# Per-head second moments of the keys: full products against upper blocks in two column groups

## The diff under test

`sums` computes, of each symmetric 128 x 128 block, only the rows 0 to 63 with all columns and the rows 64 to 127 with columns 64 to 127. Heads 0 to 3 go to output partitions 0 to 63 (one half of the array's columns) and heads 4 to 7 to partitions 64 to 127 (the other half). The sums of t use the ratios as weights and X as the moving side, four matmuls in one go after tile 3. Sums 1 now stands directly behind sums 0, ahead of projection 2. The banks are copied to a packed tile `tri`, GpSimd halves the blocks on the diagonal, four DMAs place the parts into `a_all`, and in the query stage `mirror` transposes each head's block and VectorE adds the transpose to it.

```diff
@@ sums
-                xr = X[:, t, :]
-                mm(PS[:, 5, :], xr, Y[:, j, 0:512], t == 0, t == KT - 1)
-                ins = mm(PS[:, 6, :], xr, Y[:, j, 512:1024], t == 0, t == KT - 1)
-                if j == 1:
-                    pe.wait_ge(*at("kr", b * QUADS + c + 1))
-                    mm(PS[:, 7, 0:H + 1], X[:, t - 1, :], kr[:, c % 2, 0, :], c == 0, False)
-                if j >= 1:
-                    ins = mm(PS[:, 7, 0:H + 1], xr, kr[:, c % 2, j, :], False, t == KT - 1)
+                heads = Y[:, j, :].rearrange("p (h d) -> p h d", d=D)
+                for i, (bank, c0, _) in enumerate(BLOCKS):
+                    n = D - BLOCK * i
+                    for g in range(SIDES):
+                        ins = mm(PS[BLOCK * g:BLOCK * g + BLOCK, bank, c0:c0 + EACH * n]
+                                 .rearrange("p (h n) -> p h n", h=EACH), X[:, t, BLOCK * i:BLOCK * i + BLOCK],
+                                 heads[:, EACH * g:EACH * g + EACH, BLOCK * i:D],
+                                 t == 0 and c0 == 0, t == KT - 1)
+                if j == NQ - 1:
+                    pe.wait_ge(*at("kr", b * QUADS + c + 1))
+                    for k in range(NQ):
+                        r = BLOCK * (k % SIDES)
+                        ins = mm(PS[r:r + BLOCK, 6, T_COL:T_COL + P], kr[:, c % 2, k, :],
+                                 X[:, c * NQ + k, :], False, c == QUADS - 1)
                 ins.then_inc(mark("a_ps"), 1)
@@ step on TensorE
                 if prev:
                     sums(b, c - 1, 0)
+                    sums(b, c - 1, 1)
                 if cur:
                     project(b, c, 2)
                 if nxt:
                     turn_x(G0 + 1, c + 1)
-                if prev:
-                    sums(b, c - 1, 1)
                 if cur:
                     project(b, c, 3)
@@ ScalarE, end of a batch
-                    act.activation(a_all[:, bass.ds(b, 1), :].rearrange("p a n -> p (a n)"),
-                                   PS[:, 5:7, :].rearrange("p a n -> p (a n)"), ACT.Copy).then_inc(mark("a_ev"), 1)
+                    act.wait_ge(*at("a_in", b * (16 * SIDES * SIDES)))
+                    act.activation(tri[:, 0:T0 - T_COL], PS[:, 5, 0:T0 - T_COL], ACT.Copy)
+                    act.activation(tri[:, T0 - T_COL:T0 + P], PS[:, 6, 0:T_COL + P], ACT.Copy).then_inc(mark("a_ev"), 1)
@@ GpSimd
+            def halve_blocks(b):
+                pool.wait_ge(*at("a_ev", b + 1))
+                for i, (_, _, c0) in enumerate(BLOCKS):
+                    n = D - BLOCK * i
+                    part = tri[:, c0:c0 + EACH * n].rearrange("p (h n) -> p h n", h=EACH)[:, :, 0:BLOCK]
+                    pool.tensor_scalar(part, part, 0.5, None, ALU.mult)
+                pool.tensor_copy(t4[:, b, :], tri[:, T0:T0 + P]).then_inc(mark("tri"), 1)
@@ SyncE, place_blocks: 4 DMAs a batch
+                        sp.dma_start(a_all[BLOCK * i:BLOCK * i + BLOCK, bass.ds(b, 1), :]
+                                     .rearrange("p a (h d) -> p (a h) d", d=D)[:, EACH * g:EACH * g + EACH, BLOCK * i:D],
+                                     tri[BLOCK * g:BLOCK * g + BLOCK, c0:c0 + EACH * n]
+                                     .rearrange("p (h n) -> p h n", h=EACH)) \
@@ query stage: TensorE turns t once, and 2 halves a batch; VectorE adds each half
+            def mirror(k):
+                if k % 2 == 0:
+                    pe.wait_ge(*at("a_in", (k // 2 + 1) * (16 * SIDES * SIDES)))
+                if k >= 2:
+                    pe.wait_ge(*at("mirror", k - 1))
+                for n in range(4):
+                    ins = turn(PS[:, k % 2, n * P:(n + 1) * P],
+                               a_all[:, k // 2, (k % 2 * 4 + n) * D:(k % 2 * 4 + n + 1) * D])
+                ins.then_inc(mark("mirror_ps"), 1)
+            def mirrored(k):
+                dve.wait_ge(*at("mirror_ps", k + 1))
+                half = a_all[:, k // 2, k % 2 * 512:k % 2 * 512 + 512]
+                dve.tensor_tensor(half, half, PS[:, k % 2, :], ALU.add).then_inc(mark("mirror"), 1)
```

More of the change, by code:

```diff
@@ L50 @@
     "pool": {},
[1 row of a table removed]
+    "act": {"a_ev": 1, "a_in": 1, "k_norm": 1, "e0_T0": 1, "e0_T1": 1, "e0_h": 1},
     "dve": {"t_ev": 1, "k_ratio": 6, "y": 4, "e0_add0": 1, "e0_add1": 1, "e1_add0": 1, "e1_add1": 1, "e1_h": 1},
@@ L233, in perceiver_two_layers @@
         Y = view([NQ, H * D])
+        T0 = 768
+        tri = view([T0 + P])
+        t4 = view([B, P])
         kst = sb("kst", [P, NQ, 6])
@@ L242, in perceiver_two_layers @@
         kt2 = sb("kt2", [P, NQ, H])
-        kr = sb("kr", [P, 2, NQ, H + 1])
+        kr = sb("kr", [P, 2, NQ, 64])
         used[0] = 0
@@ L388, in stage @@
             return not (static(i) and i * 2 + p == E), not (static(i) and i * 2 + p == 0)
+        BLOCK = 64
+        SIDES = D // BLOCK
+        EACH = H // SIDES
+        BLOCKS = [(5, 0, 0), (6, 0, 512)]
+        T_COL = 256
         Z_BANKS = (2, 4, 5)
@@ L503, in _, with place_blocks @@
                         .then_inc(mark("w_all"), 16)
+            def place_blocks(b):
+                for i, (_, _, c0) in enumerate(BLOCKS):
[5 more added lines that the diff above has]
+                                     .rearrange("p (h n) -> p h n", h=EACH)) \
+                            .then_inc(mark("a_in"), 16)
             with sp.Fori(1, B) as b:
@@ L508, in _ @@
                     load_ctx(b, c)
+                sp.wait_ge(*at("tri", b))
+                place_blocks(b - 1)
             def load_mask(b):
@@ L516, in _ @@
             load_mask(1)
+            sp.wait_ge(*at("tri", B))
+            place_blocks(B - 1)
             sp.wait_ge(*at("kp_const"))
@@ L656, in rstd_of @@
                     .then_inc(mark(name + "_rstd"), 1)
+            def halve_blocks(b):
+                pool.wait_ge(*at("a_ev", b + 1))
+                for i, (_, _, c0) in enumerate(BLOCKS):
+                    n = D - BLOCK * i
+                    part = tri[:, c0:c0 + EACH * n].rearrange("p (h n) -> p h n", h=EACH)[:, :, 0:BLOCK]
+                    pool.tensor_scalar(part, part, 0.5, None, ALU.mult)
+                pool.tensor_copy(t4[:, b, :], tri[:, T0:T0 + P]).then_inc(mark("tri"), 1)
+            pool.memset(a_all[:, :, :], 0.0)
+            for b in range(B - 1):
+                halve_blocks(b)
             rstd_of("ln0")
             rstd_of("ln0b")
+            halve_blocks(B - 1)
             pool.wait_ge(*at("q_mean"))
@@ L1061, in ratio @@
                     dve.wait_ge(*at("msum", G0 + 1))
+                    if not (static(b) and G0 == 0):
+                        dve.wait_ge(*at("kr", G0))
                     m = msum[:, c % 2, :, :]
@@ L1125, in step @@
                     queries_scaled()
[L1126 to L1129, removed]
             norm_stats(0, 0)
@@ L1142, in _ @@
                               ALU.subtract).then_inc(mark("wbar_lo"), 1)
+            ch(dve.memset(kr[:, :, :, :], 0.0))
             ch(dve.memset(kr[:, :, :, H:H + 1], 1.0))
@@ L1146, in _ @@
             phase_a(dve, step, ch, QUADS * 4)
-            dve.wait_ge(*at("t_ev", B))
+            def mirrored(k):
+                dve.wait_ge(*at("mirror_ps", k + 1))
+                half = a_all[:, k // 2, k % 2 * 512:k % 2 * 512 + 512]
+                dve.tensor_tensor(half, half, PS[:, k % 2, :], ALU.add).then_inc(mark("mirror"), 1)
             dve.wait_ge(*at("rows_in", 16 * (NB - 2)))
@@ L1159, in _ @@
             ch(dve.tensor_tensor(q2[:, :], q1[:, :], qsum[:, :], ALU.mult))
+            dve.wait_ge(*at("t_ps"))
+            dve.tensor_reduce(out=t_all[:, :, :],
+                              in_=PS[:, 2, :].rearrange("p (b j h) -> p b h j", b=B, j=SIDES)[:, :, 0:H + 1, :],
+                              axis=AX.X, op=ALU.add).then_inc(mark("t_all"), 1)
+            mirrored(0)
+            mirrored(1)
             for b in range(B):
+                if b >= 2:
+                    mirrored(2 * b - 2)
+                    mirrored(2 * b - 1)
                 dve.wait_ge(*at("q_sq", b + 1))
@@ L1186, in _ @@
                               axis=AX.X, op=ALU.add).then_inc(mark("covsum"), 1)
+            dve.wait_ge(*at("t_all"))
             dve.tensor_reduce(out=meanx[:, 0:1], in_=xnT[:, :], axis=AX.X, op=ALU.add)
@@ L1197, in _ @@
                             PS[:, 3, 0:2 * H].rearrange("p (h a) -> p h a", a=2)).then_inc(mark("feats"), 1)
+            mirrored(6)
             dve.wait_ge(*at("h1_ps"))
@@ L1202, in _ @@
             dve.tensor_scalar(h8m[:, 1:2], h8m[:, 1:2], EPS, None, ALU.add).then_inc(mark("wp_var"), 1)
+            mirrored(7)
             dve.wait_ge(*at("wp_rstd"))
@@ L1582, in sums @@
                     pe.wait_ge(*at("a_ev", b))
-                    pe.wait_ge(*at("t_ev", b))
-                xr = X[:, t, :]
-                mm(PS[:, 5, :], xr, Y[:, j, 0:512], t == 0, t == KT - 1)
-                ins = mm(PS[:, 6, :], xr, Y[:, j, 512:1024], t == 0, t == KT - 1)
-                if j == 1:
```

(33 more changed lines are left out.)

## What the kernel has to compute

```python
f_q, f_k, f_v = proj(q), proj(k), proj(v)          # layer norm, then @ w_in.T: 8 heads of 128
cosine_sim = einsum('hqnd,hqmd->hqnm', f_q, f_k) / (qn[..., :, None] * kn[..., None, :])
k_ratio = 2.0 * minimum(k_var, 1.0) / (k_var + 1.0)
var_component = einsum('hqn,hqm->hqnm', q_ratio, k_ratio)
mixed = cw * cosine_sim + vw * cosine_sim * decorr_scale + ww * var_component
out = einsum('hqnm,hqmd->hqnd', mixed, f_v)        # f_v is f_k: keys and values are both ctx
```

## Baseline

| what | value |
|---|---|
| time, median of 3 | 834.06 us (832.31 to 834.67) |
| profiled execution | 832.07 us, its span 830.0 us |
| key stage | from about 20 us to 262 us of the span |
| query stage of this layer | about 262 us to 330 us |
| TensorE busy over the span | 725.2 us (87%) |
| VectorE, ScalarE, GpSimd busy | 542.5 (65%), 403.5 (49%), 70.6 us (9%) |
| mean granted TensorE clock | 0.933 of full speed |

### One profiled run, no edit

How to read it: one execution, slowest core, us unless ns; L and a number is a source line. 1 busy time by engine, 2 the same in 40 slices (tenths; PEclk the granted TensorE clock), 3 DMA queues, 4 the chain that set the end, 5 groups by cost and what they waited for, 6 DMA issues and landing times.

```text
span 830.0 us, 16478 instructions
## 1 busy us (share of the span) xinstructions
PE 725.2 (87%) x5904; PEld 490.4 (59%) x5904; DVE 542.5 (65%) x1512; ACT 403.5 (49%) x1391; POOL 70.6 (9%) x75
## 2 busy tenths in 40 slices
PE   3899999999988898659984899999999982749997
PEld 2666666666655668448872455555555552227886
DVE  5667677676754747562237789898889815465554
ACT  2766766667653450344431366666666652014331
POOL 3000000000000400020001111111111002300000
PEclk9999999999999999669995799999999995878999
DMA  5100000010104000507634035456183014001100
GB/s 169 48 13 27 13 16 22 13 63 0 36 18 51 1 1 2 202 6 160 137 53 101 1 39 80 91 78 78 53 114 42 3 38 115 0 26 51 52 25 13
DMA packets 34774, 42.56 MB, mean 51 GB/s; under 512 B 3723, under 2 KB 28694, under 8 KB 32406
## 3 DMA queue, kind: packets, MB, share of 16 engines
q1 hardware_dynamic: 34710, 41.71, 24.2%
HBM read 25.71 MB, written 0.26 MB: 31 GB/s over the span
## 4 chain that ended last, share of the span: by engine, by line
PE 78%; DVE 11%; issue 5%; ACT 4%; POOL 1%; DMA 1%; POOLq 0%; SPq 0%; DVEq 0%
PE banks L1544 73%; PE banks L1547 5%; ACT sb_maskT L766 1%; DVE sb_xn L997 1%; DVE sb_arena L1177 1%; POOL sb_rstd L655 1%; DVE sb_arena L457 1%; DVE sb_stats L984 1%; DMA sb_w<-in_L_xattn_w_in 1%; DVE sb_xn L1386 0%; POOL sb_arena L457 0%; PE banks L1759 0%; ACT sb_arena L740 0%; DVE sb_ctxT_lo L1257 0%; DVE sb_arena L1386 0%
## 5 line engine op out<-in xcount | busy, mean ns | idle before, releaser
L1544 PE MATMUL banks<-sb_kp 128*128 128x512 f32 (+1 forms) x704 | 175.7, 391 | 5.8 <-DVE sb_kp L1052 4.4
L922 ACT ACTIVATE sb_w<-banks 128x1024 f32<-128x1024 f32 x128 | 131.1, 1025 | 83.4 <-PE banks L1544 83.0
L1544 PE MATMUL banks<-sb_arena 128*128 128x512 f32 (+1 forms) x368 | 151.1, 545 | 17.8 <-DVE sb_arena L457 6.6
L766 ACT ACTIVATE sb_maskT<-banks 128x128 f32<-128x128 f32 x512 | 134.3, 330 | 45.8 <-PE banks L1544 44.4
L1544 PEld LDWEIGHTS banks<-sb_kp 128*128 128x128 f32 x704 | 121.7, 195 | 34.7 <-issue 7.4
L766 ACT ACTIVATION_READ_ACCUMULATOR sb_maskT<-banks 128x1 f32 x512 | 123.6, 262 | 0.0
L1386 DVE CUSTOM_DVE_ANT_0 sb_arena<-banks,sb_a_all 128x512 f32<-128x512 f32 x128 | 88.4, 691 | 24.2 <-PE banks L1544 24.2
L1544 PEld LDWEIGHTS banks<-sb_arena 128*128 128x128 f32 x368 | 63.0, 197 | 63.2 <-issue 52.9
L1386 DVE CUSTOM_DVE_ANT_0 sb_xn<-banks,sb_a_all 128x512 f32<-128x512 f32 x128 | 87.8, 686 | 0.0
L1544 PE MATMUL banks<-sb_w,sb_vaug 128*9 128x128 f32 x2048 | 80.4, 275 | 0.6 <-ACT sb_w L922 0.6
L1085 DVE TENSOR_TENSOR sb_arena<-sb_arena,sb_kw 128x1024 f32<-128x1024 f32 x64 | 77.9, 1221 | 0.0
(11 more groups left out here) (278 smaller groups left out, 1004.1 us busy)
## 6 DMA issues: line engine op xcount, KB each, us to landing
sb_kp<-sb_ctxT_hi SPq DMA_DIRECT2D x64, 128.0 KB, 4.3
sb_ctxT_hi<-in_ctx SPq DMA_DIRECT2D x16, 256.0 KB, 2.8
sb_arena<-in_ctx SPq DMA_DIRECT2D x16, 256.0 KB, 4.5
sb_w<-in_L_ffn_w SPq DMA_DIRECT2D x16, 256.0 KB, 3.9
sb_kp<-sb_ctxT_lo SPq DMA_DIRECT2D x32, 128.0 KB, 4.5
sb_w<-in_L_ffn_w SPq DMA_DIRECT2D x8, 512.0 KB, 3.4
sb_ctxT_lo<-in_mask_Bx1xSxS_ik SPq DMA_DIRECT2D x2, 1024.0 KB, 6.4
sb_ctxT_hi<-in_mask_Bx1xSxS_ik SPq DMA_DIRECT2D x2, 1024.0 KB, 6.7
```

What stands on the lines that cost most here:

```text
L766: ins = act.activation(sq[:, j % 2, h * D:(h + 1) * D], PS[:, 1 + 2 * (j % 2) + h // 4, h % 4 * D:(h % 4 + 1) * D], ACT.Square, accum_out= ...
L922: act.activation(pexp[:, t % 2, :], PS[:, 2 * (t % 2):2 * (t % 2) + 2, :] .rearrange("p a n -> p (a n)"), ACT.Exp, scale=float(D) ** -0.5) \
L1544: return pe.matmul(dst, lhsT, rhs, start=start, stop=stop, skip_group_check=True)
```

## Expected

The prediction took the loop through VectorE's Y of tile 1 to bound key steps at 14.3 to 14.7 us; key steps -2 to +5, last steps -2, query +3 to +4 and clock 3 us led to 838 us, range 826 to 853.

## On the chip

Run time went up by 0.93%.

| | before | after |
|---|---|---|
| time, median | 833.18 us (4 runs, 827.78 to 834.67) | 840.25 us (4 runs, 838.91 to 842.77) |
| ratio | | 1.0093, 95% interval 1.0062 to 1.0124 |
| span of the profiled execution | 830.0 us | 837.3 us |
| one steady key step | 14.62 us | 15.09 us |
| end of the last key sums | 262.1 us | 269.0 us |

A forecast was written before the change was run, and what follows sets the result against it.

The forecast's parts named there:

- The loop: Key steps: from the means through VectorE to Y of tile 1 and back through TensorE, 14.3 to 14.7 us against 14.4.
- Its first half: Key step, from the means through VectorE to Y of tile 1: 5.9 us.
- The way back: Key step, from Y of tile 1 back through TensorE (sums, projections, turn and means): 8.4 to 8.8 us.
- The step before: Key stage of the kernel before: a step of about 14.4 us in which TensorE has no gap.
- The saving: Key stage: three sums and the cheaper t save about 2 us of TensorE work a step, over 30 us in 16 steps.
- That both column groups run at once: Half-width products in the key stage: both column groups should run together, making them worth 0.43 us a tile.
- The query stage: Eight transposed halves of 0.43 us on TensorE and eight additions of 0.7 us on VectorE, partly in gaps: +3 to +4 us.
- The clock in the key steps: Waits of nearly 2 us may bring half clock in some steps: adds 0 to 12 us, counted as 3.
- the key steps: Key stage, the steps' change in time taken together: -2 to +5 us.
- The last step: End of the key stage, the last steps without projections: -2 us.
- The forecast total: Whole kernel: likeliest 838 us, range 826 to 853; chances faster 0.25, within 0.3% 0.2, slower 0.55.

## Looking back

### Why the prediction was right

**The main cause.** The kernel became slower because `sums` 1 was moved to directly behind `sums` 0 on TensorE, while VectorE has its operand, Y of tile 1, ready only 5.9 us after the means of the keys. In the old order a projection and a transpose group (1.4 and 0.4 us) filled this time. Now TensorE stood 1.71 us idle in every step and did that work after it, and the step grew from 14.62 to 15.09 us. The order alone, put into the old kernel, cost 24.3 us (833.4 to 857.7 us); with the old order and the rest of the change the kernel took 821.0 us; with the new order and VectorE making that operand first, 829.0 us.

**The loop, right in mechanism and short by 0.4 us.** The prediction said that almost nothing of the saving reaches the time, because a loop from the means through VectorE to Y of tile 1 and back through TensorE would take 14.3 to 14.7 us. Its first half was right: forecast 5.9 us, measured 5.97 us from the means to the start of sums 1. The way back was put at 8.4 to 8.8 us and took 9.12 us. It holds three passages between narrow and full-width work, at 0.1 us and more each (next paragraph), which the forecast put at nothing. The step before was put at 14.4 us, with the means at about 119.4 and at 133.86; they start at 119.24, and every steady step from start to start is 14.62 us. So the step grew by 0.47 us where the forecast mean was 0.1 us.

**The saving, mis-sized.** The prediction counted about 2 us of TensorE work a step, over 30 us in all. Its own terms do not give this: three sums at 0.43 us are 1.3 us, and the sums of t became only 0.1 to 0.2 us shorter (0.6 to 0.7 us before, 0.53 us after); it takes all four sums of a step to come near 2 us. With every wait taken away (order put back and the square root moved) a step was 13.53 us of TensorE alone: 1.09 us less than before. Full-width sums took 1.72 us a tile, and narrow ones 1.31 us each when two tiles stand in a row, as counted. But a single tile between two full-width pieces took 1.44 us, and the projections ahead of and behind narrow work grew, from 1.39 to 1.52 us and from 1.47 to 1.58 us. Each passage between full and half width costs 0.1 to 0.13 us, and that order has six of them in a step, about 0.7 us: four tiles at 0.41 us and 0.1 to 0.2 us for t, less these 0.7 us, is the 1.0 to 1.1 us that was left. That changing the tiling mode drains the array is what the Trainium skill says (TensorEngine Tiling (Array Packing), section Tiling Modes); the trace agrees in that every passage costs 0.1 to 0.13 us, but no run shows that draining is what takes this time.

**That both column groups run at once, right.** It was read from four-group matmuls of the attention. For 64-column groups the traces of the changed kernel show 1.31 us for a tile whose recorded passes would take 2.6 us one after another (four of 512 columns at 0.43 us and four of 256 columns at half of that).

**The query stage, right in work and wrong in the sum.** Forecast +3 to +4 us, measured +1.4 us. Without the mirrored halves the stage took 2.7 us less, close to what was counted. The difference is the clock: before, a stretch at half clock (granted clock 0.50 from 269 to 271 us) fell onto the query projections, and after it did not. That was luck for the new kernel, and no run set it on purpose. The windows of the kernel before (busy us and instructions of PE, PEld, DVE, ACT, POOL, then the granted clock, DMA share and GB/s):

```profile
265.00:270.00 5.00, 4.38 (x19) 2.78 (x20) 0.70 (x5) 1.39 (x4) 0.00 (x0) 0.83 0.00 0
270.00:275.00 5.00, 4.69 (x10) 1.70 (x8) 2.23 (x2) 4.01 (x5) 1.95 (x2) 0.83 0.00 0
```

and of the kernel after:

```profile
269.00:279.00 10.00, 8.78 (x52) 5.97 (x51) 1.47 (x9) 6.32 (x11) 2.50 (x4) 1.00 0.46 66
```

**The clock in the key steps, not confirmed.** The prediction set aside 3 us for waits of nearly 2 us that might lower TensorE's clock. In the steady steps, from 60 to 232 us, they never did. Near the end, where TensorE waits longest, the clock falls before and after alike. The changed kernel has one more fall, at 32 to 37 us, but the cause isn't the moved `sums`: it comes ahead of the first of them, behind a wait of 1.70 us for the first quads, and with the order put back the same matmuls are as long (5.50 us, against 3.92 us in the kernel before, where a wait of 1.73 us lowered nothing). The windows after:

```profile
30.00:60.00 30.00, 26.42 (x136) 16.38 (x138) 21.35 (x67) 19.43 (x139) 0.00 (x0) 0.94 0.06 18
60.00:100.00 40.00, 34.80 (x204) 21.18 (x202) 28.39 (x88) 25.96 (x183) 3.04 (x3) 1.00 0.04 9
...
200.00:232.00 32.00, 28.72 (x162) 17.64 (x162) 22.91 (x72) 21.28 (x149) 2.85 (x3) 1.00 0.16 46
...
250.00:254.00 4.00, 3.78 (x14) 1.26 (x16) 3.96 (x7) 0.00 (x0) 0.00 (x0) 0.67 0.00 0
```

**The last step, right.** The final sums without projections were forecast 2 us shorter. From the last quad's means to the end of the sums it is 22.8 us before and 20.7 us after.

**The sum.** By the two traces: key steps +8.2 us (first means to last means, 220.0 to 228.2 us), start +0.8 us, last steps -2.1 us, the turns and the query stage together +1.4 us, the rest of the kernel -1.0 us, which gives the +7.3 us of the spans. The forecast total was +4 us, though the middles of its own terms (+1.5 for the key steps, -2, +3.5 and 3 for the clock) add up to +6 us. It came out right in sign and near in size, and the nearness is in part luck: the loop was too small by 0.4 us in each of some 15 steps, and the reserve for the clock and 2 us of the query stage stood on the other side.

**Why the rest of the change gives only 12 us with the good order.** The larger part of the missing saving is the miscount above and the 0.7 us of passages in each step. Then a second loop comes up. With the old order of TensorE restored, ScalarE stood 3.3 us before a square root that waits for VectorE's statistics, ahead of the squares of tiles 2 and 3, and a step took 13.9 us on average. With the square root at the end of the step it took 13.53 us, all TensorE, though the time of the kernel, 819.8 us, could not be told from that with the order alone put back.

### What to carry to other kernels

When work on the busiest engine is made shorter, do not also move the consumer of another engine's result forward: look up in the timeline when its operand is ready, and keep the independent pieces between the two. The price of a wait in a pipelined loop is found by following the loop once around (signal, other engine, wait, back to the signal), not by adding busy times. When narrow products are mixed with full-width ones, count the passages between them, and put the narrow pieces in a row only where their operands are there.

### What the runs showed of the hardware

- A passage between full-width and two-column-group matmuls cost 0.1 to 0.13 us, also for the transposes: a group of four took 0.53 us ahead of narrow work and 0.43 us ahead of full-width work in the kernel before.
- Nearly the same wait was followed by a fall of TensorE's clock in one run and not in another. The last sums followed a wait of 2.07 us in the changed kernel and took 5.70 us at full clock (granted clock 1.00); in the run without the mirrored halves they followed a wait of 2.05 us and took 7.20 us, at 0.76 on average.
- A stage that nothing touched, from the transpose at about 680 us to the one at about 733 us (causal attention), took 53.3 us in the changed kernel with sums 1 put back and 56.6 us in the changed kernel with VectorE making Y of tile 1 earlier. Its granted clock was 0.76 and 0.71. The window of that stage in the first of the two:

```profile
680.00:733.00 53.00, 27.27 (x92) 12.36 (x92) 31.05 (x37) 4.92 (x7) 12.73 (x4) 0.76 0.10 27
```

and in the second:

```profile
684.00:741.00 57.00, 30.78 (x93) 13.65 (x94) 31.44 (x38) 4.92 (x7) 12.73 (x4) 0.71 0.11 29
```

That is 3 us in a stage whose instructions are the same in both. It may be why the runs of one kernel spread over 5 to 9 us (815 to 821 us, 828 to 837 us). The stage starts at another time in each run, but no experiment set this start on purpose, so the cause stays open.
